# Attention on 32-row tiles of TensorE, its operands stacked by 0/1 products on the engine, with a new order of steps

## The chip, the cores and the metric

The kernel runs as one program on the 8 cores of one Trainium2 chip. Each core takes 4 of the 32 sequences (1024 tokens) and nothing passes between cores. The metric is the device time of the slowest core, in microseconds (us); the median of the runs shown counts.

## The reference

One layer: a layer norm without weights, then attention and a mixture of experts on the same normed tokens, both added to the input. D = 128, 16 heads of 8 elements, sequences of 256, 32 experts of 64 hidden elements in 4 groups (the 2 best groups stay, then the 4 best experts), and one shared expert of 128.

```python
xn = _layernorm(x, axis=-1)
# attention
q = (xn @ Wq.T + bq).reshape(B, L, H, hd); k = ...; v = ...
q = _apply_rope(q, cos, sin); k = _apply_rope(k, cos, sin)
scores = jnp.einsum('bqhd,bkhd->bhqk', q, k) / np.sqrt(hd)
attn = jax.nn.softmax(scores, axis=-1)
out = jnp.einsum('bhqk,bkhd->bqhd', attn, v).reshape(B, L, D) @ Wo.T + bo
# experts
topk_idx, topk_w = _route(tokens, router_weight, router_bias)
hidden_vals = jax.nn.silu(tokens @ gate_w.T) * (tokens @ up_w.T)      # each of 32 experts
mixed = (sel * topk_w).sum(1)                                          # 4 of 32 count
shared = (silu(x @ shared_gate_w.T) * (x @ shared_up_w.T)) @ shared_down_w.T
x = x + out + mixed + shared
```

All is float32. Where the kernel uses the faster form fp32r, it splits each operand into a rounded part and the rest and sums three products (part 1 by part 1, part 2 by part 1, part 1 by part 2).

## The kernel before

**Tokens.** A core's 1024 tokens are two halves of 512 (i = 0, 1). They are normed, transposed and split (`xs`), then `project(i, n)` makes the keys (n = 0) and queries (n = 1), each straight and with halves swapped for the rotation; `values_in` makes values and router logits. VectorE rotates half 0 (`rope`), ScalarE and GpSimd half 1 (`keep_late`, `rope_late`).

**Attention operands.** The products of a score have 8 elements by 3 parts, 24 rows. Before, the 24 rows of each of four heads lie in one stack of 96 rows. The queries of a head stand in its own 24 rows with zeros in the other heads' (`QM`, cleared at the start and copied), so that a product over 96 rows gives one head. The stacks are made by DMA alone: `spill_out(i, n)` writes the parts to DRAM, `load_k` and `load_q` read them back in the stacked order. A row 96 (`LMROW`) holds minus the row maximum on the query side, and 1 on the key side.

**Attention work.** 16 units u (4 sequences by 4 head groups) of four steps, one head a step. `maxima(s)` (L517): two products of 128 queries by 256 keys into one bank, reduced by VectorE (L964). `turn_max` (L552) transposes the maxima of a unit, `negate` negates them and writes them by DMA from ScalarE's queue into row 96. `scores(k)` (L530) is one product of 512 columns with the maximum in it, 8 steps behind (`BACK`); ScalarE takes the exponential (L711); `values` (L546) multiplies by V, a head per 32 columns of the array, summed over two key blocks, with a 1 in V for the sum. `keep_out`, `turn_out` (L558), `divide`, `turn_back` (L563) and `project_out` (L568) finish two head groups, then a sequence.

**Experts.** 34 units m (2 halves by a shared expert and 16 pairs of routed ones): `gate` and `up`, three products of 512 columns each (L448 to L450), tanh on ScalarE (L725), `gated` (L994) and `times_up` (L1000) on VectorE, `weighted` on GpSimd (L817) by the routing weights, spread over partitions by DMA (`spread`, L377), and `down` (L606), a plain float32 product that adds up in one bank. `split_expert` splits an expert's weights on ScalarE (L656) and GpSimd (L796); the third chunk of them is loaded into the place of the second (`load_experts(2)`).

**Order.** It is written by hand: all engines walk through the same `STEPS`. `half(s)` gives a step half an expert unit (gate or up); the first units stand at steps -3 to 2. `warm` puts products without use on TensorE. VectorE does the routing of half 0 (`route`, ten parts) before the steps and that of half 1 within them. Small results share one bank `MB`: each use waits until the one before it has been read (`misc_done`, `misc_used`).

Of the kernel before, what the change touches and what calls it, by code (L numbers as in the profile page):

```python
# [6 lines left out]
F32 = mybir.dt.float32  # L7
# [25 lines left out]
NH = NA // 2  # L33
NB = T // L
QB = L // P
PARTS = 3
STACK = 32 * PARTS
LMROW = STACK

# [3 lines left out]
C_COS, C_SIN, C_ID, C_SMALL = 0, L, 2 * L, 2 * L + P  # L43
# [5 lines left out]
BACK = 8  # L49
PVLAG = 2  # L50

FIRST_HALVES = {-3: 0, -2: 1, -1: 2, 2: 3}
PAUSE = 6
QM_SLOTS = 2 * GROUPS
WIDE_SLOTS = 2
WARM_ROUTING = 12, 7
WARM_STEPS = {4: 6, 8: 6}
WARM = 7
ROUTE_PARTS = 10
ROUTE_GATE = 7  # L60
ROUTING = 19
ROUTE_STEP = 6
SPLIT_LEAD = 3
CHUNK_WAIT = 1
Y_WAIT = 7
CHAIN = 6
# [3 lines left out]
def constants():  # L70
# [6 lines left out]

    dim = np.tile(np.repeat(np.arange(HD), GROUPS), GH)
# [5 lines left out]
    return np.concatenate([cos, sin, np.eye(P, dtype=np.float32), np.tile(small, (P, 1))], axis=1)  # L84


def program(nc, x, moe_w, attn_w, wo_w, biases, router_b, table, out):
    B = x.shape[0]
    NTOK = B * L
    NT = NTOK // T  # L90
    NTB = NTOK // P
    assert NT == 2 and x.shape[1] == L and x.shape[2] == D
    AU = B * GROUPS
    ASTEPS = 4 * AU
    MU = NT * KINDS
    x_rows = x.rearrange("b l d -> (b l) d")
    out_rows = out.rearrange("b l d -> (b l) d")

    def blocks_of(ap, r0, n):
        return ap[r0:r0 + n, :].rearrange("(a p) c -> p a c", p=P)  # L100

    DOWN_LAG = 3
    last_step = ASTEPS - 1 + BACK + PVLAG + 6
    last_moe = 2 * (MU - 1 + DOWN_LAG) + 1 + PAUSE - len(FIRST_HALVES)
    STEPS = range(min(FIRST_HALVES), max(last_step, last_moe) + 4)  # L110

    NONE = -100

    def half(s):
        return s - PAUSE + len(FIRST_HALVES) if s >= PAUSE else FIRST_HALVES.get(s, NONE)

    def turns_at(s):

        q, uses = half(s), []
        uses += [("w", i) for i in range(NT) if W_STEPS[i] == s]  # L120
        if s % 4 == 0 and 1 <= s // 4 <= AU:
            uses.append(("max", s // 4 - 1))
        c, r = divmod(s - (8 + BACK + PVLAG), 8)
        if r == 1 and 0 <= c < AU // 2:
            uses.append(("out", c))
        c, r = divmod(s - (8 + BACK + PVLAG) - 3, 8)
        if c % 2 == 1 and r == 0 and 0 <= c < AU // 2:
            uses.append(("back", c // 2))
        c, r = divmod(s - (8 + BACK + PVLAG) - 4, 8)
        if c % 2 == 1 and r == 0 and 0 <= c < AU // 2:  # L130
            uses.append(("wo", c // 2))
        for i in range(NT):
            if q == 2 * ((i + 1) * KINDS - 1 + DOWN_LAG) + (3 if i == NT - 1 else Y_WAIT):
                uses.append(("y", i))
        return uses

    W_STEPS = (-1, 31)

    LOGITS_IN = [-(-NA * (i + 1) // 3) for i in range(NT)]

    def expert_split_at(q):

        e = q // 2 + SPLIT_LEAD
        if q % 2 == 0 and CHUNKS[1] <= e < CHUNKS[2] and q // 2 >= 2:
            return e

        e -= CHUNK_WAIT
        return e if q % 2 == 0 and CHUNKS[2] <= e < KINDS else None

    LAST_Y = ("y", NT - 1)  # L150
    misc = {}
    step_of = {}
    for s in STEPS:
        for use in turns_at(s):
            step_of[use] = s

            if use != LAST_Y:
                misc[use] = len(misc)
    assert len(misc) == NT + AU + AU // 2 + 2 * B + NT - 1

    with ExitStack() as stack:
# [6 lines left out]
        bank = [stack.enter_context(nc.psum_tensor(f"bank{n}", [P, T], F32)) for n in range(8)]  # L168
        GB, UB, MXB, SB, PVB, YB, MB = bank[0], bank[1], bank[2], bank[3:5], bank[5], bank[6], bank[7]

        bank_of_max = lambda s: bank[2 + s % 4] if s < BACK else MXB


        XB, QKB, VB = bank[0:2], bank[2:6], (bank[6], bank[7], bank[0])
# [3 lines left out]
        tab = sb("tab", [P, C_END])  # L178
        bias = sb("bias", [P, BEND])
# [4 lines left out]
        stage = sb("stage", [P, 2, max(b - a for a, b in zip(CHUNKS[1:], CHUNKS[2:])), 128])  # L184
# [5 lines left out]
        eps = sb("eps", [P, 1])  # L190
        tmpa = sb("tmpa", [P, NTB])
# [4 lines left out]

        PT = sb("PT", [P, 4, T])
        ropea, ropeb = (PT[:, 0, :], PT[:, 2, :]), (PT[:, 1, :], PT[:, 3, :])
        ropesum = ropea

        late = PT
        qk1 = sb("qk1", [P, 2, T], F32R)
        qk2 = sb("qk2", [P, 2, T], F32R)
        QM = sb("QM", [P, QM_SLOTS, GH, L], F32R)
        KS = [sb(f"KS{b}", [P, GROUPS, L], F32R) for b in range(B)]
        V = sb("V", [P, NTB, HEADS, 32])
        MX = sb("MX", [P, 2, GH, QB])
        NM = sb("NM", [GH * QB, 2, P], F32R)
        OT = sb("OT", [P, 2, L])
        rs = sb("rs", [P, QB, 8])  # L210
        ON = sb("ON", [P, QB, HEADS, HD])
        OTn = sb("OTn", [P, L])

        chain = sb("chain", [P, CHAIN, T])
# [107 lines left out]
        def _(sp):  # L324
            def load_experts(c):

                a, b = CHUNKS[c], CHUNKS[c + 1]
                if c == 2:
                    sp.wait_ge(w2_done, splits_before(a))
# [75 lines left out]
            for s in STEPS:  # L405
                q = half(s)
                for i in range(NT):
                    if s == W_STEPS[i]:
                        keep_weights(i)
# [700 lines left out]
```

## Time and profile before

| | us |
|---|---|
| median of three runs | 208.1 (207.25 to 208.51) |
| span of the profiled execution, slowest core | 205.7 |
| spans of the eight cores | 201.4 to 205.7 |
| busy: TensorE products | 169.3 (82%) |
| busy: VectorE | 134.8 (66%) |
| busy: ScalarE | 82.9 (40%) |
| busy: GpSimd | 71.1 (35%) |

The span runs from the first to the last instruction of the core. The median is 2.4 us above it. PE is TensorE (products), PEld its weight loads, DVE is VectorE, ACT ScalarE, POOL GpSimd, SP SyncE, and a q behind a name means its queue. Products overlap in TensorE, so the time that one takes is the distance of its start from the next one's, not the duration in its row.

### The profile page before, as it was taken

How to read it: one execution, taken by the hardware profiler on the slowest of the kernel's cores; microseconds unless marked ns; L12 is line 12 of the kernel's file. 1: busy time of each engine (PE TensorE's matmuls, PEld its weight loads, DVE VectorE, ACT ScalarE, POOL GpSimd, SP SyncE). 2: the span in 40 equal slices, each digit the busy share in tenths (PEclk: the TensorE clock that was granted, in tenths of full speed). 3: DMA queues.
4: the chain of work that ended last, by engine and by line, in shares of the span. 5: the costliest groups of instructions: out<-in, count | busy, mean ns of one | idle time of the engine just before them, and what ended most of it. 6: DMA issues, size and time to landing. Idle time of an engine off the chain costs nothing.

```text
span 205.7 us, 3749 instructions; the slowest of 8 cores (201.4 to 205.7 us)
## 1 busy us (share of the span) xinstructions
PE 169.3 (82%) x940; PEld 112.6 (55%) x940; DVE 134.8 (66%) x324; ACT 82.9 (40%) x167; POOL 71.1 (35%) x62
## 2 busy tenths in 40 slices
PE   0069982601969999987899999999999999999993
PEld 0056972501856656653576565656657666665522
DVE  3458999500697988894976667667676677654512
ACT  0056570301023554624455554373344445436440
POOL 8232571352033453142574322132224322332200
PEclk9999998755696999999999999999999999999999
DMA  4866932422595328694254032123133031230001
GB/s 94 246 171 242 273 79 95 151 88 73 132 204 122 105 102 270 184 190 112 69 116 103 13 104 67 39 77 107 55 100 100 6 102 43 65 104 1 0 0 54
DMA packets 13924, 21.88 MB, mean 106 GB/s; under 512 B 1584, under 2 KB 6960, under 8 KB 13680
## 3 DMA queue, kind: packets, MB, share of 16 engines
q1 hardware_dynamic: 12832, 20.96, 37.6%
q10 hardware_dynamic: 1072, 0.69, 1.5%
q8 instruction: 9, 0.15, 0.3%
q14 instruction: 11, 0.09, 0.2%
HBM read 16.19 MB, written 3.80 MB: 97 GB/s over the span
## 4 chain that ended last, share of the span: by engine, by line
PE 62%; DMA 22%; SPq 5%; DVE 4%; issue 3%; ACT 1%; POOL 1%; ACTq 0%; DVEq 0%; POOLq 0%
PE bank L606 13%; PE bank L517 9%; DMA spill<-qk 8%; PE bank L546 8%; PE bank L448 7%; PE bank L449 7%; PE bank L530 7%; PE bank L450 6%; DMA woT<-wo_w 6%; DMA stage<-moe_w 6%; SPq L337 2%; PE bank L558 2%; DMA QM<-spill 2%; SPq L331 1%; DVE PT L870 1%
## 5 line engine op out<-in xcount | busy, mean ns | idle before, releaser
L817 POOL TENSOR_TENSOR chain<-chain,WB 128x512 f32<-128x512 f32 x31 | 39.7, 1283 | 73.4 <-DVE chain L1000 59.9
L964 DVE TENSOR_REDUCE MX<-bank 128x2 f32<-128x512 f32 x64 | 43.9, 689 | 25.0 <-PE bank L517 24.5
L517 PE MATMUL bank<-KS,QM 96*128 96x256 f32 x128 | 41.1, 406 | 14.4 <-DMA QM<-spill 10.8
L711 ACT ACTIVATE PT<-bank 128x512 f32<-128x512 f32 x64 | 38.0, 594 | 29.0 <-PE bank L530 29.0
L517 PEld LDWEIGHTS bank<-KS,QM 96*128 96x128 f32 x128 | 22.5, 198 | 40.6 <-issue 40.3
L994 DVE SCALAR_TENSOR_TENSOR chain<-chain,bank 128x512 f32<-128x512 f32 x34 | 23.3, 684 | 23.3 <-ACT chain L725 23.1
L606 PE MATMUL bank<-chain,wd 128*128 128x512 f32 x68 | 35.6, 605 | 0.0
L725 ACT ACTIVATE chain<-bank 128x512 f32<-128x512 f32 x34 | 20.3, 596 | 35.3 <-PE bank L450 35.3
L448 PE MATMUL bank<-xs,wm 128*128 128x512 f32 x68 | 29.2, 430 | 4.3 <-DVE chain L994 3.6
L449 PE MATMUL bank<-xs,wm 128*128 128x512 f32 x68 | 27.5, 405 | 0.0
L450 PE MATMUL bank<-xs,wm 128*128 128x512 f32 x68 | 27.3, 402 | 0.0
L530 PE MATMUL bank<-QM,KS 97*128 97x512 f32 x64 | 26.0, 407 | 1.3 <-ACT PT L711 1.3
L1000 DVE SCALAR_TENSOR_TENSOR chain<-chain,bank 128x512 f32<-128x512 f32 x34 | 23.3, 685 | 3.9 <-PE bank L450 2.1
L444 PE MATMUL bank<-tab 128*128 128x128 f32 x76 | 12.1, 326 | 12.0 <-DMA tab<-table 12.0
L546 PE MATMUL bank<-PT,V 128*32 128x256 f32 x256 | 20.5, 391 | 0.0
L444 PEld LDWEIGHTS bank<-tab 128*128 128x128 f32 x76 | 12.0, 242 | 12.3 <-issue 12.0
L448 PEld LDWEIGHTS bank<-xs,wm 128*128 128x128 f32 x68 | 13.2, 193 | 6.8 <-issue 6.8
L796 POOL TENSOR_TENSOR wm<-stage,wm 128x256 fp32r<-128x256 f32 x12 | 8.8, 732 | 21.7 <-ACT wm L656 21.6
L530 PEld LDWEIGHTS bank<-QM,KS 97*128 97x128 f32 x64 | 12.2, 190 | 5.1 <-issue 2.4
L450 PEld LDWEIGHTS bank<-xs,wm 128*128 128x128 f32 x68 | 13.2, 194 | 3.0
L606 PEld LDWEIGHTS bank<-chain,wd 128*128 128x128 f32 x68 | 11.6, 195 | 4.2 <-issue 1.1
L449 PEld LDWEIGHTS bank<-xs,wm 128*128 128x128 f32 x68 | 13.4, 198 | 0.8 <-issue 0.7
(104 smaller groups left out, 167.5 us busy)
## 6 DMA issues: line engine op xcount, KB each, us to landing
WB<-wide SPq DMA_DIRECT2D x32, 256.0 KB, 4.1
spill<-qk SPq DMA_DIRECT2D x12, 256.0 KB
stage<-moe_w SPq DMA_DIRECT2D x2, 768.0 KB, 13.6
QM<-QM SPq DMA_DIRECT2D x1, 1536.0 KB, 9.4
KS<-spill SPq DMA_DIRECT2D x4, 384.0 KB, 11.1
QM<-spill SPq DMA_DIRECT2D x16, 96.0 KB
wd<-moe_w SPq DMA_DIRECT2D x1, 1088.0 KB, 14.6
WB<-moe_w SPq DMA_DIRECT2D x1, 640.0 KB, 11.3
```

The costliest lines, as they stand in the source:

```text
L444: pe.matmul(MB[:, 0:P], ident, ident, start=True, stop=True)
L448: pe.matmul(out, w1, x1, start=start, stop=False)
L449: pe.matmul(out, w2, x1, start=False, stop=False)
L450: return pe.matmul(out, w1, x2, start=False, stop=stop)
L517: last = pe.matmul(bank_of_max(s)[:, q * L:(q + 1) * L], QM[0:STACK, u % QM_SLOTS, h, q * P:(q + 1) * P], KS[b][0:STACK, g, :], start=True ...
L530: pe.matmul(SB[k % 2][:, :], KS[b][0:LMROW + 1, g, kb * P:(kb + 1) * P], QM[0:LMROW + 1, u % QM_SLOTS, 2 * hp:2 * hp + 2, :].rearrange("p ...
L546: last = pe.matmul(PVB[32 * j:32 * j + 32, (g % 2) * L:(g % 2 + 1) * L], V[:, b * QB + kb, GH * g + j, :], PT[:, k % 4, e * L:(e + 1) * L] ...
L606: pe.matmul(YB[:, :], wd[:, e], chain[:, m % CHAIN, :], start=(e == 0), stop=(e == KINDS - 1)).then_inc(d_done, 1)
L711: act.activation(PT[:, k % 4, :], SB[k % 2][:, :], ACT.Exp, scale=1.0 / float(np.sqrt(np.float32(HD)))).then_inc(p_done, 1)
L817: pool.tensor_tensor(chain[:, m % CHAIN, :], chain[:, m % CHAIN, :], WB[:, w % WIDE_SLOTS, r % 2, :], ALU.mult).then_inc(c_done, 1)
L964: v.tensor_reduce(MX[:, u % 2, h, :], bank_of_max(s)[:, :].rearrange("p (q c) -> p q c", q=QB), AX.X, ALU.max).then_inc(mx_used, 1)
L994: v.scalar_tensor_tensor(ch, ch, 1.0, GB[:, :], ALU.add, ALU.mult).then_inc(a_done, 1)
```

## The change

**Operands.** `Q4` and `K4` hold each head of a group in its own 32 partitions: 24 rows and, at row 24, the maximum (queries) or 1 (keys). No zeros are needed. Half 0's stacks are made on TensorE by `stack_up(n)`: eight products of 32 rows by a 0/1 matrix `sel` (built by GpSimd) into four banks, copied by ScalarE in two pieces of 1024 columns (`keep_stack`); the 1 of row 24 comes in as the bias. Half 1 still goes through DRAM, in its own steps (`spill_out` at 5 and 9, `load_stack` at 7 and 11, 12 DMAs each).

**Attention.** A step now takes a pair of heads: 32 pairs. `attention(p, k)` issues eight products of 256 columns, alternating between the maxima of pair p and the scores of pair k = p - 5, each over 24 or 25 rows. The four of a round lie in four row tiles and write to four banks (`MSB`). One VectorE reduction and one exponential now read 1024 columns. The maxima and the scores have one buffer each, where maxima had one and at first four, and scores two. The maxima's place in `MX` is widened to 128 columns with zeros. Their write into the stack goes through SyncE's queue (`put_max`, two DMAs a unit). `values(u)` takes all of a head group at once, 16 instructions, into `MB`, and `keep_out`, `turn_out` and `divide` work by head group.

**Experts.** A step holds a whole unit: gate ahead of the attention's products, up behind, at steps -2 to 36 without 1, 3, 5, 7 and 9. The weighting starts at step 4, `down` a step later, at most two a step. The chain has 11 slots (6 before), the spread weights three (2). Half 1's shared expert comes last. All of `stage` has its own place, so the third chunk is loaded at the start.

**Start and rest.** x and the output are laid out by partition on the host; the identity comes in a DMA of its own; ScalarE's tables are loaded ahead of their use by two activations without use; the rotation's second product and sum go through PSUM. Routing works on four blocks an instruction instead of two by two. The `warm` calls within the steps are gone. Each expert unit's instructions are as before.

```diff
-BACK = 8
-PVLAG = 2
-FIRST_HALVES = {-3: 0, -2: 1, -1: 2, 2: 3}
-WIDE_SLOTS = 2
-CHAIN = 6
+BACK = 5
+UNITS_AHEAD = 2
+UNIT_SKIPS = (1, 3, 5, 7, 9)
+WEIGH_FROM = 4
+TURN_WEIGHTS = 0, 13
+WIDE_SLOTS = 3
+CHAIN = 11
...
+            def load_stack(n):
+                sp.wait_ge(spilled[n], 32)
+                place = (K4, Q4)[n]
+                for h in range(GH):
+                    for t, part in enumerate(((0, 0, 1), (0, 1, 0))[n]):
+                        r = QUAD * h + HD * t
+                        sp.dma_start(raw(place[r:r + HD, :, T:2 * T]),
+                                     spill[n, part].rearrange("(g h d) c -> h d g c", g=GROUPS, h=GH)[h]).then_inc(stack_in[n], 16)
+            def put_max(u):
+                b, g = divmod(u, GROUPS)
+                sp.wait_ge(misc_used, misc["max", u] + 1)
+                for q in range(QB):
+                    c = b * L + q * P
+                    sp.dma_start(raw(Q4[MROW:P:QUAD, g, c:c + P]), raw(NM[q * GH:(q + 1) * GH, u % 2, :])).then_inc(m_in[u % 2], 16)
...
+            def stack_up(n):
+                if n == 0:
+                    pe.wait_ge(late_done, 4)
+                    pe.wait_ge(sel_set, 6)
+                wait(pe, stack_kept, 2 * n)
+                pe.wait_ge(qk2_done, n + 1)
+                for part, src in ((2 * n, qk1), (2 * n + 1, qk2)):
+                    for g in range(GROUPS):
+                        r = QUAD * g
+                        last = pe.matmul(MSB[:, g, :], sel[r:r + QUAD, part].rearrange("p h t d -> p (h t d)"), src[r:r + QUAD, n, :],
+                                         start=(part % 2 == 0), stop=(part % 2 == 1))
+                last.then_inc(stack_done, 1)
...
+                for n in range(QB):
+                    for e in range(2):
+                        if p is not None:
+                            r = QUAD * (2 * hp + e)
+                            c = b * L
+                            most = pe.matmul(MSB[:, e, n * L:(n + 1) * L], Q4[r:r + ROWS, g, c + n * P:c + (n + 1) * P],
+                                             K4[r:r + ROWS, g, c:c + L], start=True, stop=True)
+                        if k is not None:
+                            r = QUAD * (2 * hk + e)
+                            c = bk * L
+                            score = pe.matmul(MSB[:, 2 + e, n * L:(n + 1) * L], K4[r:r + ROWS + 1, gk, c + n * P:c + (n + 1) * P],
+                                              Q4[r:r + ROWS + 1, gk, c:c + L], start=True, stop=True)
...
             for s in STEPS:
+                m = unit_at.get(s)
+                for use in uses_before(s):
                     turn(use, TURNS[use[0]])
+                if m is not None:
+                    gate(m)
+                p = s if 0 <= s < PSTEPS else None
+                k = s - BACK if 0 <= s - BACK < PSTEPS else None
+                attention(p, k)
+                for use in uses_between(s):
+                    turn(use, values)
+                if m is not None:
+                    up(m)
+                if s < 0:
+                    stack_up(s + 2)
+                for m in downs_at(s):
                     down(m)
+                for use in uses_after(s):
+                    turn(use, TURNS[use[0]])
```

`attention` waits ahead of its products for the last pair's maxima to be reduced (`mx_used`) and for the last pair's exponential (`p_done`), and in every second step for the maxima of the unit in the stack (`m_in`). VectorE walks a step as: divide, a part of the routing (steps 3 to 12), gated, maxima, times_up. The maxima of unit u are turned at step 2u + 2, its scores taken at 2u + 5 and 2u + 6, its values at 2u + 7, turned at 2u + 8; `turn_back` and `project_out` stand at steps 17, 25, 33 and 39.

## Rows read from the trace of the kernel before

**Rows 1.** The page: busy time by engine, granted clock in 40 slices

```profile
PE 169.3 (82%) x940; PEld 112.6 (55%) x940; DVE 134.8 (66%) x324; ACT 82.9 (40%) x167; POOL 71.1 (35%) x62
...
PEclk9999998755696999999999999999999999999999
```

**Rows 2.** Windows: stretch, length, busy us (instructions) of PE, PEld, DVE, ACT, POOL, clock, DMA share, GB/s

```profile
51.00:62.00 11.00, 9.03 (x51) 8.06 (x51) 8.96 (x15) 1.17 (x3) 2.00 (x2) 0.81 0.75 166
83.00:98.00 15.00, 12.80 (x75) 7.84 (x71) 11.28 (x38) 6.12 (x14) 4.61 (x5) 1.00 0.68 154
106.50:170.20 63.70, 63.70 (x375) 40.63 (x378) 43.45 (x71) 30.13 (x62) 19.44 (x16) 1.00 0.26 71
```

**Rows 3.** Chain of waits: start, length in us, what it was

```profile
30.28 16.69 DMA spill<-qk
...
106.50 0.57 PE bank L546 x8
...
170.19 0.57 PE bank L546 x8
```

**Rows 4.** Timeline of TensorE: start, us to the end of the last, instruction

```profile
101.73 0.39 PE L530 MATMUL bank<-QM,KS 97*128 97x512 f32 x1
102.06 0.64 PE L546 MATMUL bank<-PT,V 128*32 128x256 f32 x8
102.63 0.50 PE L517 MATMUL bank<-KS,QM 96*128 96x256 f32 x2
102.97 0.40 PE L448 MATMUL bank<-xs,wm 128*128 128x512 f32 x1
103.20 0.39 PE L449 MATMUL bank<-xs,wm 128*128 128x512 f32 x1
...
103.88 1.02 PE L606 MATMUL bank<-chain,wd 128*128 128x512 f32 x2
...
104.98 0.39 PE L448 MATMUL bank<-xs,wm 128*128 128x512 f32 x1
```

**Rows 5.** Groups by form: busy us, mean ns of one, idle before

```profile
L964 DVE TENSOR_REDUCE MX<-bank 128x2 f32<-128x512 f32 x64 | 43.9, 689 | 25.0 <-PE bank L517 24.5
L711 ACT ACTIVATE PT<-bank 128x512 f32<-128x512 f32 x64 | 38.0, 594 | 29.0 <-PE bank L530 29.0
L994 DVE SCALAR_TENSOR_TENSOR chain<-chain,bank 128x512 f32<-128x512 f32 x34 | 23.3, 684 | 23.3 <-ACT chain L725 23.1
L989 DVE TENSOR_TENSOR x_all<-bank,x_all 128x256 f32<-128x256 f32 x4 | 1.7, 418 | 0.2 <-DVE x_all L986 0.2
```

**Rows 6.** Groups by form: weight loads and transposes of TensorE

```profile
L517 PEld LDWEIGHTS bank<-KS,QM 96*128 96x128 f32 x128 | 22.5, 198 | 40.6 <-issue 40.3
L546 PEld LDWEIGHTS bank<-PT,V 128*32 128x32 f32 x256 | 5.0, 108 | 9.8 <-issue 9.8
```

**Rows 7.** Timeline of ScalarE and VectorE ahead of the steps

```profile
10.58 1.28 ACT L738 ACT_TABLE_LOAD   x1 [10.58 <-DVE var L1025]
...
26.78 2.54 ACT L681 ACTIVATE PT<-bank,bias 128x512 f32<-128x512 f32 x4
...
25.76 0.30 DVE L926 TENSOR_SCALAR sc<-sc 128x64 f32<-128x64 f32 x2 [0.21 <-ACT sc L692]
...
37.35 0.36 DVE L957 SCALAR_TENSOR_TENSOR wgt<-wgt,wsum 128x64 f32<-128x64 f32 x2
...
51.16 0.69 DVE L964 TENSOR_REDUCE MX<-bank 128x2 f32<-128x512 f32 x1 [10.88 <-PE bank L517]
```

**Rows 8.** Timeline of SyncE's queue: issues, us that the group took

```profile
25.08 9.90 SPq L337 DMA_DIRECT2D spill<-qk  x6
...
55.68 3.45 SPq L352 DMA_DIRECT2D QM<-spill  x4
```

**Rows 9.** Timeline of the end: last values, last sum

```profile
197.95 0.64 PE L546 MATMUL bank<-PT,V 128*32 128x256 f32 x8
...
203.05 0.42 DVE L989 TENSOR_TENSOR x_all<-bank,x_all 128x256 f32<-128x256 f32 x1 [0.17 <-DVE x_all L986]
```

More of the change, by code:

```diff
@@ L110, in program @@
[L110 to L134, printed above, removed]
-        return uses
@@ L137, in program @@
[L137 to L150, printed above, removed]
+    NTB = x.shape[1]
+    NT = NTB // NA
+    B = NTB // QB
+    NTOK = NTB * P
+    assert NT == 2 and x.shape[0] == P and x.shape[2] == D
@@ L427, in _ @@
-                m = (q - 3) // 2
-                if q % 2 == 1 and 0 <= m < MU and m % KINDS and pair_of(m) % 2 and spreads < NT * PAIRS // 2:
+                        if i == 0:
+                            for w in range(WIDE_SLOTS):
+                                spread(w)
+                            spreads = WIDE_SLOTS
+                for n in range(2):
+                    if s == 5 + 4 * n:
+                        spill_out(n)
+                    if s == 7 + 4 * n:
+                        load_stack(n)
@@ L429, in _ @@
+                done = sum(1 for m in range(MU) if 0 <= weigh_step[m] < s)
+                while spreads < NT * PAIRS // 2 and 2 * (spreads - WIDE_SLOTS + 1) <= done and s > TURN_WEIGHTS[2 * spreads // PAIRS] + 1:
                     spread(spreads)
@@ L575, in turn_y @@
                 return last
-            TURNS = {"w": weights, "max": turn_max, "out": turn_out, "back": turn_back, "wo": project_out, "y": turn_y}
+            TURNS = {"w": weights, "max": turn_max, "pv": values, "out": turn_out, "back": turn_back, "wo": project_out, "y": turn_y}
             def first(m, kind, out, done):
-                i, e = divmod(m, KINDS)
+                i, e = ORDER[m]
                 if i == 0 and (e == 0 or e >= CHUNKS[1]):
@@ L1065, in _ @@
                     if kind == "wo":
[L1066 removed]
+                        add((kind, n), n * QB, QB)
                     if kind == "y":
[L1068 removed]
+                        add((kind, n), n * NA, NA)
+                if 0 <= s - ROUTE_FROM < ROUTE_PARTS:
+                    route(1, s - ROUTE_FROM)
+                m = unit_at.get(s)
+                if s >= 0 and m is not None:
+                    gated(m)
+                if 0 <= s < PSTEPS:
+                    maxima(s)
+                if s >= 0 and m is not None:
+                    times_up(m)
+            add_last()
 def kernel(L0_attn_x, L0_attn_Wq, L0_attn_bq, L0_attn_Wk, L0_attn_bk, L0_attn_Wv, L0_attn_bv, L0_attn_Wo, L0_attn_bo,
```

721 lines of the change are left out of this document (342 added, 379 removed).

## The prediction

> **What bounds the kernel now.** I read the busy shares and the clock by slices first [rows 1]: TensorE has products for 82% of the span, and its granted clock falls in slices 6 to 12, from about 31 to 67 us. So there are two regimes. The windows [rows 2] set them apart: from 106.5 to 170.2 us TensorE is busy for all 63.7 us at the full clock while VectorE works 43.45, so TensorE's own work sets the pace; from 51 to 62 it is busy 9.03 of 11 at 0.81 of the clock. The chain of waits names what holds the start [rows 3]: 16.69 us for the spilled stacks to land, after which the queries still have to come back, until the first reduction of maxima on VectorE at 51.16 [rows 7]. In the window from 83 to 98 TensorE loses another 2.2 us [rows 2].
>
> **The pace of the dense stretch, as it is.** In [rows 3] the first and the last of 16 groups of values stand 63.69 us apart, 15 intervals of 4.246, each holding one expert unit and two heads. I rebuild it from the distances of starts in [rows 4]. A 512-column fp32r product takes 0.23 (L448 to L449), six of a unit 1.37. From L606 to the next L448 there are 1.10 for `down` and two maxima products. A column of the fp32 product costs twice one of fp32r, so `down` is four times 0.215, 0.86, and a 256-column maxima product 0.12. Eight instructions of values take 0.57 to the next start; if one by one they would be 8 x 0.215 / 2 = 0.86 even at the price of half a `down` instruction, so the column tiles do run side by side. Around them I read 0.33 - 0.23 = 0.10 before (L530 to L546), 0.34 - 0.24 = 0.10 behind (L517 to L448), and some 0.1 within. I take 0.15 for each change between whole-array and tiled products. Interval: 1.37 + 0.86 + maxima 0.48 + scores 0.46 + values 0.57 + 0.2 + small transposes and output projection 0.26 = 4.20, against 4.246 measured. The terms hold.
>
> **The dense stretch after.** Per step, one expert unit and one pair, the same work as an interval. Expert products stay 1.37 + 0.86. The small transposes stay 0.26. Values: 16 instructions every second step, 2 x 0.43 plus a little, 1.0, so 0.50 a step, with one more change every second step, 0.08. Two changes around the attention group, 0.30. The group itself is eight 256-column products in four row tiles. The trace has no row tile. Lower bound: all four of a round run as one, two rounds of 0.12, 0.24. Upper bound of the likely range: they queue as L517 does, 8 x 0.12 = 0.96. The weight loads speak for something between: a load of 128 columns is in its row for 198 ns, one of 32 for 108 [rows 6], so 96 columns cost 0.09 and 128 about 0.12, as much as 256 columns of product at fp32r. The change needs eight full loads where an interval had four for maxima and two for scores. The nearest row for tiles is L546, whose loads and products overlap; it is nearer to the lower bound, but its loads are narrow. I take 0.48: two rounds, each of a load and a stream that don't hide each other. Sum: 1.37 + 0.86 + 0.26 + 0.50 + 0.08 + 0.30 + 0.48 = 3.85, 0.40 less than 4.246.
>
> The Trainium skill, "TensorEngine Tiling (Array Packing)", Key Properties, says that a change of tiling mode drains the engine; the gaps of 0.10 to 0.15 around L546 agree, and the sum counts two and a half of them a step where an interval had two. The Trainium skill, "TensorE: Matmul & The Clock Gate", Part 3, gives a speedup of 3.07 for four row tiles of 512 columns; by it the group would be an estimated 0.31 and the time 4.6 us lower than mine, between the forecast and the second rival.
>
> **What must keep up.** VectorE in a step: `gated` and `times_up` 0.68 each and a reduction of 1024. From 256 to 512 columns a VectorE operation grows from 418 to about 690 ns [rows 5], so 1024 cost 0.69 + 0.54 = 1.23. With half a `divide` (0.25) that is 2.84, below 3.85; in steps 3 to 12 a routing part comes on top, 0.95 to 1.1 each, since ten parts and one `gated` took 25.76 to 37.7 [rows 7]. So steps 10 to 12 are near 4.0. ScalarE: the exponential of 512 is 0.594 [rows 5], of 1024 at most twice that; tanh and the copies about 1.2. GpSimd was busy 19.44 of 63.7 us for the same 15 units of weighting [rows 2], 1.3 a step, and a split of an expert comes on top for 14 steps. Neither sets the pace. The single maxima buffer must be read before the next group. From the end of a gate: tanh 0.6, gated 0.68, reduction 1.23, four handovers of 0.1 give 2.9, while TensorE takes 3.4 (without values) to its next group. It fits by 0.5, which is thin.
>
> **The start.** Half 1's keys and queries are in SBUF at 29.3 before (L681) [rows 7]. The table load of 1.28 at 10.58 leaves the path, and the rest of the norm is no longer held by GpSimd's split of the attention weights; a second table load goes the same way, and the rotation's sum reads PSUM. I put the gain at 3 us, so `stack_up(0)` runs at 26 to 27 (0.6 to 1.9 for eight 512-column products), two copies of 1.0 follow to 29. `stack_up(1)` stands behind `up(1)`, which waits for `gated(0)` and `times_up(0)`, which stand among the routing parts: 31, with its copies 33 to 34. The DMA of [rows 3] is off this path. But VectorE first finishes the routing, which before took 12 us from 25.76 to 37.7; with two more expert operations and 3 us earlier that is about 36. The first reduction comes at 36.5 instead of 51.16. What the removed wait uncovers is VectorE's routing, and it costs about 2.5 of the 17 us.
>
> **Steps 0 to 9.** One buffer of maxima, so each step is a serial chain, and TensorE waits. A pair of steps, even with an expert unit, odd without: gate and tanh 1.4 (2.0 at 1.2 GHz, where a product takes twice as long; the window from 51 to 62 is between the two levels [rows 2]), gated 0.68, reduction 1.23, times_up 0.68, routing 0.95, reduction 1.23, handovers 0.4: 6.5, a little less for the first two, which have no routing. Five pairs give 30. Step 10 starts at 35 + 30 = 65. Before, at 65 us, five expert units had their gates and five and a half pairs their maxima; now it is seven and ten.
>
> **The sum.** 65. Steps 10 to 12: 12. Steps 13 to 31: 19 x 3.85 = 73.2. `MB` is one chain: `turn_back` stands right behind `turn_out` and waits for `divide` (0.75), the next maxima transpose behind `project_out` waits for an addition (0.6), the routing weights and y wait 0.7 each: 4.1 within these steps. Steps 32 to 36, scores alone: 5 x 3.6 = 18 and 1.3 of `MB`. Values in step 37 end 1.3 later: 174.9. The rest goes by [rows 9]: from 198.6, the end of L546, to the span's end 205.7 are 7.1; one more `down` and smaller pieces make 7.7. That is 182.6. The third chunk of expert weights has its place from the start, so the 2.2 us of 83 to 98 do not come back.
>
> **SyncE's queue.** `load_stack` issues 12 DMAs. Four of `load_q` took 3.45 us [rows 8], so 12 take 10.4, and `put_max` waits behind them, as do the spreads. A spill issue took 9.90 / 6 = 1.65. The maxima have three steps, 11.5 us, until their scores. Load at step 7, next maxima at step 8, needed at step 11: it just fits, with a landing of 2 to 4 us, or it doesn't by up to 3, twice. I take 1.5 in all, between 0 and 6. Span 184.1. The median stood 2.4 above the span: 186.5 us.
>
> **Rivals.**
> - *The row tiles queue.* Loads of 128 columns at fp32r come one by one (0.12 each). For: [rows 6]. Against: L546 overlaps. The group costs 0.96: 0.48 x 22 steps + 0.24 x 5 = 11.8 more, 198.3 us. Chance 0.18.
> - *The row tiles are as fast as the streams.* 0.24 a group: 0.24 x 27 = 6.5 less, 180 us. For: L546. Chance 0.12.
> - *SyncE's queue is late.* The two blocks of stack loads, the spills before them and the spreads behind hold the maxima by 4 to 5 us each, and half 1's weights after them: 195. Against: three steps of lead. Chance 0.06.
> - *The changes of mode eat the gain of the dense stretch and the early steps run at the low clock throughout.* 0.30 becomes 0.7 a step, 11, and ten steps lose 1 each: 207, no change. Chance 0.05.
> - *Slower.* A row tile's load can't be hidden behind the product before it in its own tile, nor beside other tiles' products: eight times load and stream, 8 x (0.12 + 0.12) = 1.9, that is 1.44 more over 22 steps and 0.72 over 5: 222 us. It decides from where the group passes 0.48 + 21.6 / 24.5 = 1.36. For: the gap behind the values in [rows 4] is such an exposed load. Against: after L546's one change its sixteen loads cost nothing. The Trainium skill, "TensorE: Matmul & The Clock Gate", Part 3, says that a load overlaps products in flight only in another row group, and the second round of a group reuses the first one's. Chance 0.09.
>
> **How the numbers follow.** My forecast, 186.5 us, has a chance of 0.50, with its own range 180 to 194. 1% is about what a measurement of this kernel can tell from no change. Faster by over 1% holds the forecast and the first three rivals, 0.86; within 1%, 0.05; slower, 0.09. The range goes from the fast tiles with the start another 5 us better, 175, to the queued tiles with a late SyncE, 203; what is outside is the last two rivals and part of the tails, under 0.2.
>
> **What would show it.** Right: first reduction at 35 to 38 us, step 10 at 62 to 68, starts of successive gates 3.7 to 4.0 apart at full clock, eight products of a group within 0.4 to 0.6, TensorE without gaps from there on. Wrong: reductions of 1024 over 1.3 us and TensorE waiting for them in the dense stretch; `m_in` waits on TensorE at steps 11 or 15; row tile products 0.12 apart or more; a low clock after 70 us.

## The result, and the profile after

The changed kernel's median is 205.18 us (199.64 to 206.07, six runs), the kernel before took 208.22 in the same comparison. In four of the six runs two cores of one die ran at 0.81 of the TensorE clock and ended some 7 us after the rest, so the comparison rests on the two others, 199.64 and 201.0, and every time below is likewise the median of the runs without such a die. The ratio is 0.9627 (95% interval 0.9571 to 0.9682), the time about 200.3 us. Forecast were 186.5. The kernel is faster, by a little over a third of what was forecast (7.9 of 21.7 us).

The cores of the profiled run; all that follows is read on core 0 unless it says otherwise:

```profile
core 0: 196.7 us, clock 0.919
...
core 6: 202.9 us, clock 0.807
...
die 0 (median of its cores): 196.8 us, clock 0.919
die 1 (median of its cores): 200.5 us, clock 0.852
```

The first reductions on VectorE, its timeline on core 0 (start, us, engine, instruction, in brackets the idle time and its releaser):

```profile
33.29 1.22 DVE L956 TENSOR_REDUCE MX<-MSB 128x4 f32<-128x1024 f32 x1
34.42 0.68 DVE L991 SCALAR_TENSOR_TENSOR chain<-chain,UB 128x512 f32<-128x512 f32 x1
35.55 1.23 DVE L956 TENSOR_REDUCE MX<-MSB 128x4 f32<-128x1024 f32 x1 [0.45 <-PE MSB L530]
41.56 0.69 DVE L985 SCALAR_TENSOR_TENSOR chain<-chain,GB 128x512 f32<-128x512 f32 x1 [4.79 <-ACT chain L729]
42.17 1.22 DVE L956 TENSOR_REDUCE MX<-MSB 128x4 f32<-128x1024 f32 x1
...
44.33 1.18 DVE L899 TENSOR_TENSOR sfc<-sc,rbias 128x128 f32<-128x128 f32 x1
45.44 1.21 DVE L956 TENSOR_REDUCE MX<-MSB 128x4 f32<-128x1024 f32 x1
...
49.94 1.22 DVE L956 TENSOR_REDUCE MX<-MSB 128x4 f32<-128x1024 f32 x1
```

The first one comes at 33.29 where it was 51.16 [rows 7]. That is 17.9 us less, but it sets the slowest core of before against core 0 of after. Over the eight cores the first reduction came at 46.0 to 51.2 us before and at 31.7 to 35.9 now, so by the medians (49.3 and 33.0) the start gave 16 us. The cores of one execution differ by 4 us in it, which matters wherever two kernels are compared by the time of one event on one core. In the third step VectorE idles 4.79 us for a tanh. ScalarE's timeline on core 0 says why:

```profile
34.52 0.61 ACT L674 ACTIVATE qk<-PT 128x512 fp32r<-128x512 f32 x1
40.20 0.63 ACT L674 ACTIVATE qk<-PT 128x512 fp32r<-128x512 f32 x1 [5.06 <-POOL PT L814]
40.73 0.25 ACT L693 ACTIVATE NM<-MB 8x128 fp32r<-8x128 f32 x1
40.89 0.57 ACT L729 ACTIVATE chain<-GB 128x512 f32<-128x512 f32 x1
```

The rounding of half 1's queries stands in step 1 and waits for GpSimd; the negation of the maxima and the tanh of step 2 are queued behind it.

TensorE on core 0 in the windows (length, busy us of PE, PEld, DVE, ACT, POOL, clock, DMA share, GB/s):

```profile
30.00:50.00 20.00, 12.13 (x42) 6.91 (x42) 12.54 (x36) 4.97 (x11) 10.29 (x9) 0.54 0.44 88
50.00:70.00 20.00, 16.84 (x102) 7.81 (x101) 14.07 (x34) 8.52 (x15) 6.00 (x6) 0.86 0.53 121
...
110.00:163.00 53.00, 47.54 (x334) 27.61 (x334) 34.41 (x53) 24.73 (x40) 15.34 (x12) 1.00 0.25 66
```

Where TensorE was busy for 63.7 of 63.7 us [rows 2], it now has 47.54 of 53. It is no longer the only bound of that stretch. What holds it is in its chain of waits there, core 0 (start, length, what):

```profile
99.16 0.86 PE YB L612 x2
100.02 0.23 PE MB L561 x2
...
100.42 0.68 DVE chain L991
101.10 0.13 DVE rs L963
...
101.32 0.24 DVE ON L965
...
101.69 0.41 PE MB L566 x2
...
107.62 0.46 PE MB L573 x4
...
108.24 0.43 DVE x_all L973
...
108.92 0.30 PE MB L557
```

The products of one attention group and the whole-array ones around it, TensorE's timeline on core 0:

```profile
134.23 0.40 PE L436 MATMUL GB<-xs,wm 128*128 128x512 f32 x1
134.56 0.38 PE L530 MATMUL MSB<-K,Q 24*128 24x256 f32 x1
134.56 0.38 PE L535 MATMUL MSB<-Q,K 25*128 25x256 f32 x1
134.56 0.38 PE L530 MATMUL MSB<-K,Q 24*128 24x256 f32 x1
134.56 0.38 PE L535 MATMUL MSB<-Q,K 25*128 25x256 f32 x1
134.78 0.28 PE L530 MATMUL MSB<-K,Q 24*128 24x256 f32 x1
134.78 0.28 PE L535 MATMUL MSB<-Q,K 25*128 25x256 f32 x1
...
134.99 0.50 PE L434 MATMUL UB<-xs,wm 128*128 128x512 f32 x1
135.34 0.39 PE L435 MATMUL UB<-xs,wm 128*128 128x512 f32 x1
```

Four products start together, the next four 0.22 us later, and the next whole-array product 0.21 after that: 0.43 for the group. Entering costs 0.10 (0.33 from L436 instead of 0.23) and leaving 0.12 (0.35 to L435).

The stretches by the starts of reductions on core 0, forecast beside measured:

| stretch | forecast | measured | difference |
|---|---|---|---|
| to the first reduction | 36.5 | 33.3 | -3.2 |
| reduction of step 0 to that of step 10 | 30.5 | 40.4 (73.7 - 33.3) | +9.9 |
| step 10 to step 31 | 85.5 | 91.2 (164.9 - 73.7) | +5.7 |
| step 31 to the end of the span | 31.6 | 31.8 (196.7 - 164.9) | +0.2 |

The last row of the forecast holds the 1.5 us for SyncE's queue, which the prediction adds at its end.

A pair of steps without a projection, y or weights takes 7.6 us (forecast 7.7), one with an output projection 10.6 or 12.3, with y 9.4, with the routing weights 9.3. The 12.3 (steps 16 and 17) holds a fall of the clock, again on core 0:

```profile
104.00:106.00 2.00, 2.00 (x15) 0.97 (x6) 1.54 (x2) 0.91 (x2) 0.00 (x0) 0.50 0.00 0
```

The granted clock was 0.50 there, the lower of its two levels. On cores 1, 3, 4 and 5, whose clock did not fall in that pair, the same pair took 10.7 us, and steps 10 to 31 took 89.7 to 90.3. So 1.6 of the 5.7 us in the table's third row are the clock's.

### The profile page after: what moved, and what is told of

Its sections match the earlier page's. It is cut to its first block, busy times and chain, and to the rows that moved or that the text cites. A ratio compares the mean times of both kernels' runs of the same rounds, so it can differ in the third digit from the quotient of the medians.

```text
span 202.9 us, 3508 instructions; the slowest of 8 cores (195.8 to 202.9 us)
## 1 busy us (share of the span) xinstructions
PE 169.0 (83%) x958; PEld 98.4 (48%) x958; DVE 120.2 (59%) x266; ACT 86.8 (43%) x149; POOL 67.9 (33%) x70
## 4 chain that ended last, share of the span: by engine, by line
PE 71%; DVE 10%; issue 9%; ACT 4%; DMA 2%; POOL 2%; DVEq 1%; ACTq 0%; POOLq 0%
PE YB L612 17%; PE MB L551 8%; PE UB L434 7%; PE MSB L530 6%; PE GB L434 5%; PE GB L436 4%; PE GB L435 4%; PE UB L436 4%; PE UB L435 4%; DMA x_all<-x 2%; DVE MX L956 2%; PE MB L557 2%; ACT chain L729 2%; PE MB L561 2%; PE MSB L535 1%
## 5 line engine op out<-in xcount | busy, mean ns | idle before, releaser
L985 DVE SCALAR_TENSOR_TENSOR chain<-chain,GB 128x512 f32<-128x512 f32 x34 | 23.3, 686 | 52.8 <-ACT chain L729 52.8
L612 PE MATMUL YB<-chain,wd 128*128 128x512 f32 x68 | 42.2, 716 | 0.0
L956 DVE TENSOR_REDUCE MX<-MSB 128x4 f32<-128x1024 f32 x32 | 39.0, 1218 | 0.5 <-PE MSB L530 0.5
L716 ACT ACTIVATE PT<-MSB 128x1024 f32<-128x1024 f32 x32 | 32.8, 1024 | 7.7 <-PE MSB L535 7.5
L729 ACT ACTIVATE chain<-GB 128x512 f32<-128x512 f32 x34 | 20.3, 597 | 35.7 <-PE GB L436 35.6
L991 DVE SCALAR_TENSOR_TENSOR chain<-chain,UB 128x512 f32<-128x512 f32 x34 | 23.2, 682 | 4.2 <-PE UB L436 3.8
L530 PE MATMUL MSB<-K,Q 24*128 24x256 f32 x128 | 19.0, 378 | 4.8 <-DVE MX L956 3.9
L551 PE MATMUL MB<-PT,V 128*9 128x256 f32 x256 | 19.2, 425 | 1.3 <-DVE ON L965 1.3
L434 PE MATMUL UB<-xs,wm 128*128 128x512 f32 x34 | 19.1, 563 | 0.6 <-DVE chain L991 0.6
L434 PE MATMUL GB<-xs,wm 128*128 128x512 f32 x34 | 18.6, 547 | 0.6 <-DVE chain L985 0.6
L535 PE MATMUL MSB<-Q,K 25*128 25x256 f32 x128 | 17.9, 359 | 0.0
L436 PE MATMUL UB<-xs,wm 128*128 128x512 f32 x34 | 15.3, 451 | 0.0
L435 PE MATMUL UB<-xs,wm 128*128 128x512 f32 x34 | 15.3, 450 | 0.0
L436 PE MATMUL GB<-xs,wm 128*128 128x512 f32 x34 | 15.0, 441 | 0.0
L435 PE MATMUL GB<-xs,wm 128*128 128x512 f32 x34 | 15.0, 440 | 0.0
L434 PEld LDWEIGHTS UB<-xs,wm 128*128 128x128 f32 x34 | 7.2, 213 | 10.6 <-issue 8.1
```

Of the source, the lines that this page charges most:

```text
L434: pe.matmul(out, w1, x1, start=start, stop=False)
L435: pe.matmul(out, w2, x1, start=False, stop=False)
L436: return pe.matmul(out, w1, x2, start=False, stop=stop)
L530: most = pe.matmul(MSB[:, e, n * L:(n + 1) * L], Q4[r:r + ROWS, g, c + n * P:c + (n + 1) * P], K4[r:r + ROWS, g, c:c + L], start=True, sto ...
L551: last = pe.matmul(MB[QUAD * j:QUAD * j + HV, 0:L], V[:, b * QB + kb, GH * g + j, :], PT[:, u % 2, j // 2, c:c + L], start=(kb == 0), stop ...
L612: pe.matmul(YB[:, :], wd[:, e], chain[:, m % CHAIN, :], start=(m == 0 or m == LAST_OF[0] + 1), stop=(m in LAST_OF)).then_inc(d_done, 1)
```

## The experiments

All are timed against the kernel before. The changed kernel stands at 200.3 us, a ratio of 0.963. The kernel before itself stood at 206.2 to 208.2 us beside the changed kernel and the experiments, so differences of 1 to 2 us between two experiments are better read from the ratios, and often from neither.

**e1_warm: the clock of the early steps.**

```diff
+WARM_STEPS = {1: 5, 2: 5, 3: 8, 4: 8, 5: 3, 6: 4}
+                if s in WARM_STEPS:
+                    wait(pe, misc_used, sum(len(uses_before(r) + uses_between(r) + uses_after(r)) for r in STEPS if r < s))
+                    warm(WARM_STEPS[s])
```

> The changed kernel with products without use ahead of steps 1 to 6 (5, 5, 8, 8, 3 and 4 of them), where TensorE sat idle waiting for VectorE's reductions. Theory A (what was lost against the forecast in steps 0 to 9 is mostly TensorE at 1.2 GHz): the granted clock stays at the full level through 36 to 56 us, two down products of step 5 take 1.7 us instead of 3.6, and step 10 starts about 5 us earlier; total about 5 us less than the changed kernel's fast runs of 199.6 to 201.0, near 195.5. Rival (these steps are a chain of VectorE and ScalarE, and TensorE's clock lies beside it): the clock rises and the total moves by less than 1.5 us.

199.51 us, ratio 0.963 (0.956 to 0.971). The windows of core 0 show the clock where it was meant to be:

```profile
30.00:50.00 20.00, 15.40 (x104) 11.17 (x97) 13.41 (x41) 5.96 (x11) 10.33 (x9) 1.00 0.40 84
```

1.00 instead of 0.54. From the first reduction to that of step 10 it took 38.9 us instead of 40.4, and the total fell by 0.8 us with an interval that holds the changed kernel's. The two `down` units of step 5, which took 3.73 us at the low clock, now take half of that:

```profile
52.34 1.98 PE L613 MATMUL YB<-chain,wd 128*128 128x512 f32 x4
```

Behind them stand eight products without use (1.05 us), so part of what the clock gave was paid for it. With that price in it, the low clock explains some 1.5 us of the 9.9 lost in steps 0 to 9, and not most of them.

**e2_act: ScalarE's order.**

```diff
-                if s in (0, 1):
-                    round_qk(1, s)
+                if s in (0, 2):
+                    round_qk(1, s // 2)
```

> The changed kernel with ScalarE's rounding of half 1's queries moved from step 1 to step 2, behind the tanh of that step. In the changed kernel it waited 5.07 us for GpSimd's rotation, and the maxima's negation and the tanh of unit 3 stood behind it. Theory (ScalarE's order costs): the gated operation of step 2 comes 2.5 to 4 us earlier and the total falls by 2 to 4 us, near 197.5. Rival (the wait only moves, since VectorE and the stacks are late anyway, or comes back in the low clock): under 1 us.

198.58 us, ratio 0.956 (0.948 to 0.964). The third reduction came at 38.2 instead of 42.2 on core 0, the eleventh at 70.8 instead of 73.7, but 1.9 us of both differences is the first reduction, which happened to come at 31.4 instead of 33.3. Counted from the first reduction, the third came 6.8 us later instead of 8.9, and over the eight cores the eleventh came 37.9 us later instead of 41.0 (medians). The wait was on the path of these steps. The total fell by 1.7 us, by the ratios 1.3; the intervals overlap, so that size is not certain.

**e3_mb and e6_max: the places in MB.** The first moves the maxima's turn behind the attention products and the output projection apart from its neighbours; the second only the maxima.

```diff
-        if s % 2 == 0 and 1 <= s // 2 <= AU:
-            uses.append(("max", s // 2 - 1))
...
+        uses = [("pv", u) for u in range(AU) if PV_STEP(u) == s]
+        if s % 2 == 0 and 1 <= s // 2 <= AU:
+            uses.append(("max", s // 2 - 1))
...
-    BACK_STEP = [PV_STEP(4 * b + 3) + 4 for b in range(B - 1)] + [PV_STEP(AU - 1) + 2]
+    BACK_STEP = [PV_STEP(4 * b + 3) + 2 for b in range(B)]
+    WO_STEP = [s + 2 for s in BACK_STEP[:-1]] + BACK_STEP[-1:]
```

The last three lines are in e3_mb alone, where `turn_back` stands at the end of its step.

> The changed kernel with other places in the shared bank MB: the maxima are turned behind the products of attention instead of ahead of the gate, turn_back stands at the end of the step of the next values, project_out two steps later, so that no use follows right behind one that is still being read. Theory (the chains through MB cost 3 us at each output projection and nearly 2 at the routing weights and at y): the intervals between reductions that hold an output projection fall from 10.6 to about 8.5 us per two steps, and the total falls by 6 to 8 us, near 193. Rival (TensorE's work fills these steps, the waits only show it): under 1.5 us less.

> Only the first part of the rearrangement of MB: the maxima are turned behind the products of attention instead of ahead of the gate, the output projection stays where the changed kernel has it. Theory: ahead of the gate this turn makes gate, tanh and gated wait for the reduction of the step before, so the steps up to 13 gain most (some 6 us by the intervals of the full rearrangement), and the wait for the read of weights, y and output projection ahead of a turn (0.6 to 1.1 us each, five times) goes too; total 190 to 193. Rival (most of the 14 us came from the output projection): total above 195.

e3_mb 186.25 us, ratio 0.897 (0.889 to 0.905); e6_max 189.31, 0.921 (0.909 to 0.933). No other edit gave as much: 14.0 us from the order of uses of one bank, 9 (by the ratios) to 11 (by the medians) of them by the maxima's turn alone. In e3_mb on core 0 the reductions of steps 0 to 10 span 35.9 us instead of 40.4, and those of 10 to 31 81.3 instead of 91.2. TensorE's dense stretch is nearly closed again:

```profile
110.00:149.00 39.00, 37.47 (x272) 21.72 (x274) 28.03 (x45) 19.09 (x32) 12.85 (x10) 1.00 0.26 76
```

**e13_div_only: VectorE's order.** In the changed kernel, `divide` comes behind `times_up`.

```diff
                 for kind, n in uses_after(s - 1):
-                    if kind == "out":
-                        divide(n)
                     if kind == "wo":
...
                 if 0 <= s < PSTEPS:
                     maxima(s)
+                for kind, n in uses_after(s):
+                    if kind == "out":
+                        divide(n)
                 if s >= 0 and m is not None:
                     times_up(m)
```

> The changed kernel with nothing but VectorE's divide ahead of times_up. The first turn_back and the values of every unit wait for divide, which in the changed kernel comes 0.7 us later behind times_up. Theory: 0.3 us in each of 13 pairs and 0.7 at each of three output projections, 4 to 6 us less than 200.3, near 195. Rival (the maxima turned ahead of the gate and the read of values take over the wait): under 2 us.

197.04 us, the mean of the two runs that count, against 207.26 before: a ratio of 0.951, with no interval. That is 3.3 us less than the changed kernel by the times and 2.5 by the ratios, less than expected, and too near the rival's 2 us to exclude it by the total. The rows decide better. On core 0 the pairs fall from 7.6 to 7.1 where nothing else uses MB, and one pair, of steps 10 and 11, grows from 8.8 to 10.8. There VectorE, which now takes `divide` ahead of `times_up`, waits for the turn of the outputs behind two `down` products at the low clock (granted clock 0.50 from 74 to 76 us), and `times_up` and the next reduction wait with it:

```profile
76.94 0.21 DVE L963 RECIPROCAL rs<-MB 128x8 f32<-128x8 f32 x1 [1.93 <-PE MB L561]
77.42 0.69 DVE L991 SCALAR_TENSOR_TENSOR chain<-chain,UB 128x512 f32<-128x512 f32 x1
```

**e7_mb_act, e9_actq, e10_div: what becomes the bound next.** Each adds one edit to the one before: e3_mb and e2_act together; `put_max` on ScalarE's queue instead of SyncE's; `divide` ahead.

```diff
-                for kind, n in uses_between(s):
-                    if kind == "max":
-                        put_max(n)
...
                     (negate if kind == "max" else keep_out)(n)
+                    if kind == "max":
+                        put_max(n)
```

> The rearrangement of MB together with ScalarE's rounding of half 1's queries a step later. Alone they gave 14 and about 1.5 us. If they concern different waits they add up: 184 to 185. If the gate no longer stands behind the turned maxima the tanh can be late without cost, and the total stays at 186.

> The rearrangement of MB and of ScalarE's rounding, and the maxima written into the stack from ScalarE's queue, as before the change, instead of SyncE's. In the run without this the first write of maxima stood behind six spreads and landed at 47.3 us, the fourth behind the twelve stack loads and landed at 70.0, and TensorE waited for both. Theory (SyncE's queue now sets steps 5 and 11): the step of the first scores comes 3 to 4 us earlier and step 11 some 2 us earlier, total 180 to 182 against 184.8. Rival (VectorE's routing and TensorE's low clock take its place, and ScalarE's 1.2 us an issue pair costs in every second step): within 1 us of 184.8, or above.

> The run before with VectorE's divide ahead of times_up in its step. In the dense stretch of the changed kernel the values product waited 0.2 to 0.4 us for divide in ten of its steps, since VectorE took it behind 1.22 us of reduction and 0.68 of times_up. Theory (this wait closes the two-step cycle of 7.6 us): the cycle falls to 7.3, 3 to 4 us in all over 13 pairs, 177 to 178. Rival (VectorE itself or the weight path sets 7.6): no change within 1 us.

184.53 us, ratio 0.897 (0.887 to 0.907); 184.34, 0.891 (0.882 to 0.901); 179.73, 0.870 (0.862 to 0.877). e7_mb_act has the ratio of e3_mb, so whether the two edits add up is not shown. On core 0 the first pair fell from 8.4 to 5.1 us and that of steps 4 and 5 grew from 8.2 to 11.1. Its chain there shows two landings that the changed kernel did not wait for:

```profile
41.34 5.92 DMA Q<-NM
48.21 3.71 PE YB L613 x4
...
62.55 7.42 DMA Q<-NM
```

The first maxima (2 KB a DMA) land 5.9 us after their issue behind six spreads, the fourth 7.4 us behind twelve stack loads. On ScalarE's queue the second wait goes (the reduction of step 11 comes at 70.2 instead of 72.4 on core 0), the first stays:

```profile
40.11 5.87 DMA Q<-NM
```

So the first is not SyncE's order alone. In both kernels the DMA engines were full throughout this wait (share 1.00 and 0.99 in its windows), which fits transfers that share them; this was not tried. The total changed by 0.2 us, by the ratios 1.1, inside the noise. `divide` then gave 4.6 us, more than it gave alone, and pairs of 7.0 to 7.6.

**e12_div_skips: work into the idle steps.**

```diff
-UNIT_SKIPS = (1, 3, 5, 7, 9)
+UNIT_SKIPS = (1, 3, 5)
```

> The run with divide ahead, and expert units in steps 7 and 9 too, which leaves 1, 3 and 5 without one; the units end two steps earlier. If TensorE idles in steps 7 and 9 (VectorE's routing sets them), two units of 2.2 us go into idle time there and the end comes up to 4 us earlier, and the full clock is held sooner. Rival: VectorE is full in these steps (routing part, reduction, gated and times_up make 3.6 us), so they get longer by what the end gains: within 1 us of the run with divide ahead.

178.60 us, ratio 0.863 (0.856 to 0.870), the fastest of all. Against e10_div (179.73) the difference is within the intervals: steps 5 to 10 grow from 17.8 to 23.3 us on core 0 and the end takes most of that back, as the rival had it. On core 0 TensorE is busy without a gap in its dense stretch:

```profile
110.00:160.00 50.00, 50.00 (x357) 29.01 (x356) 35.45 (x57) 23.90 (x44) 17.83 (x14) 1.00 0.23 60
```

**e14_skips_warm and e8_mb_act_warm: the clock once more.** The products without use of e1_warm in the kernel of e12_div_skips, and before that in the kernel of e7_mb_act.

> The kernel of e12_div_skips with the products without use ahead of steps 1 to 6. In e12_div_skips TensorE stood at half clock from 36 to 54 us and two pairs of down products took 3.7 us in its chain at step 5. If the clock is on the path now: two down products of step 5 in 1.7 us, total 1.5 to 2.5 us less, 176 to 177. If VectorE's routing, 10 us later in the chain, takes it all back: within 0.8 us of 178.6.

182.1 us, the mean of the two runs that count, and not faster. The chain shows the products without use themselves on the path (core 0):

```profile
33.92 2.48 PE MB L421 x10
```

e8_mb_act_warm was expected to gain 2 to 4 us over e7_mb_act if TensorE's time counted in the early steps, or nothing. It took 184.72 us, ratio 0.895 (0.886 to 0.904), so nothing; two groups of ten of these products (2.48 and 2.43 us) stand in its chain on core 0. In both kernels the clock was bought at its own price. What a full clock for nothing would give stays open.

**e4_rows, e5_serial, e11_div_serial, e15_two_tiles: what the row tiles give.** e4_rows and e15_two_tiles swap the loops over key blocks and heads, so that the first four products of a group are in two tiles and the last four in the two others; e5_serial and e11_div_serial also take the maxima's head pairs in the other order, so that a step's eight products use two tiles in all, the first four issued in one and the last four in the other.

```diff
-                for n in range(QB):
-                    for e in range(2):
+                for e in range(2):
+                    for n in range(QB):
```

```diff
-                            r = QUAD * (2 * hp + e)
+                            r = QUAD * (2 * (1 - hp) + e)
```

The second edit has its counterpart in `place` of VectorE's `maxima`.

> The changed kernel with the eight products of an attention group in another order: the two key blocks of one head's maxima and one head's scores first, then those of the other head, so that only two row tiles are in use at a time instead of four. If the four tiles run side by side (theory), the group grows from 0.43 us to about 0.85, and with the steps bound by TensorE the total rises by 0.3 to 0.4 us times 27 steps, 8 to 11 us, to about 210. If the weight loads or the banks serialise them anyway, or two tiles suffice because the next loads hide, the total stays within 2 us.

> The changed kernel with the two head pairs of a unit taken in the other order for the maxima, so that maxima and scores of a step use the same two row tiles, and with each tile's four products issued one after the other: one row tile at a time. Two tiles (the run before) cost nothing. Theory (products in one tile follow each other at 0.11 us, other tiles run beside them; the 0.43 us of a group is what two tiles need): the group takes 0.86 us, 0.43 more in each of the 22 steps with both and 0.2 in others, so some 9 to 11 us where TensorE sets the pace, less where it waits for the shared bank MB; total 205 to 210. Rival (the group is bound by something that all orders share): within 2 us of 200.

> The run before with one row tile at a time, as in the earlier run of that name. There the total rose by only 1 to 3 us, and the two-step cycle stayed at 7.6, which I read as the wait for divide hiding the longer group in every second step. Theory: with that wait gone the group's extra 0.14 to 0.2 us shows in both steps of a pair, 0.3 to 0.4 us a pair, 4 to 5 us more than the run before. Rival (one tile at a time is nearly as fast in itself): under 1.5 us more.

> The kernel of e10_div with the order of e4_rows: the products of two row tiles first, then those of the other two. One tile at a time cost 7.2 us over e10_div. If products of one tile follow each other at 0.11 us and only other tiles run beside them, two tiles at a time lie between: 2 to 4 us more, 182 to 184. If TensorE takes later instructions ahead, so that the order within a group does not matter: within 1 us of 179.7.

| kernel | edit to | us | ratio (95% interval) |
|---|---|---|---|
| e4_rows | changed kernel | 200.53 | 0.967 (0.959 to 0.974) |
| e5_serial | changed kernel | 201.75 | 0.978 (0.967 to 0.989) |
| e10_div | | 179.73 | 0.870 (0.862 to 0.877) |
| e15_two_tiles | e10_div | 180.84 | 0.874 (0.869 to 0.880) |
| e11_div_serial | e10_div | 186.94 | 0.901 (0.892 to 0.911) |

The order within a group costs nothing that these runs can tell; in e15_two_tiles the first four products still start together. With two tiles only, TensorE's timeline in e11_div_serial reads (core 0):

```profile
125.60 0.40 PE L520 MATMUL MSB<-K,Q 24*128 24x256 f32 x2
125.82 0.30 PE L525 MATMUL MSB<-Q,K 25*128 25x256 f32 x2
125.94 0.30 PE L520 MATMUL MSB<-K,Q 24*128 24x256 f32 x2
126.06 0.29 PE L525 MATMUL MSB<-Q,K 25*128 25x256 f32 x2
126.28 1.05 PE L541 MATMUL MB<-PT,V 128*9 128x256 f32 x16
```

0.68 us from the group's start to the values, against 0.44 in e10_div. The expectations spoke of one tile at a time, and that did not happen: both L520 products of a round start ahead of the first L525, though the kernel issues them in turn, so in these runs the two tiles ran side by side in spite of the order of issue. e11_div_serial costs 7.2 us over e10_div, or 0.23 a step. In the changed kernel the same edit cost 1.4 us by the times and 3 by the ratios, with intervals that touch. There TensorE waited for `divide` in the steps with values, and the longer group filled the wait: the pair stays at 7.6 us in e5_serial, where it grows from 7.0 to 7.5 in e11_div_serial. So four row tiles instead of two are worth some 7 us, and the changed kernel did not collect most of it. No run has the group on a single tile.

## Why the prediction was wrong

**The step that failed is the sum's sentence on `MB`.** It priced the shared bank at 0.75 and 0.6 us for each projection and 0.7 for weights and y, 4.1 us to step 31 and 1.3 behind it. The pairs with a projection took 3.0 us at the full clock above the others, those with y or weights 1.7 to 1.8, of which 0.67 and 0.45 are products: two of each make 7.3 us of waiting to step 31. Two things are missing in it. `divide` was priced as if VectorE were free, though it stands behind a reduction of 1.22 and `times_up` of 0.68. And the maxima's turn stands ahead of the gate, so every read that is late holds gate, tanh, gated and the next reduction too. e3_mb recovers 14.0 us by order alone and lands at 186.25. That this is the forecast's 186.5 is luck: on core 0 its start is 3.3 us better than forecast, its steps 0 to 9 are 5.4 longer and its steps 10 to 31 are 4.2 shorter.

**Steps 0 to 9 were sized too short.** 40.4 us instead of 30.5. The mechanism, a serial chain through one buffer of maxima, was right: e1_warm shows that TensorE's speed was a small part of what held it. Four terms were short, and what each cost alone does not add up to the whole. The gate waits for the reduction because of the maxima's turn (4.5 us of the 9.9 go in e3_mb). ScalarE's rounding waits 5.06 us for GpSimd, an in-order wait that I had not followed into the steps (the first pair takes 6.8 us instead of 8.9 in e2_act). Two `down` units in step 5 take 3.73 us at the low clock, which I had not put in this chain. And the routing parts were priced from [rows 7], where GpSimd does not work beside them. Within the steps three of their operations take 1.18, 1.33 and 1.27 us (L899, L919, L926), where the same lines took 0.29 for half 0. Each stands beside one of GpSimd's weighting operations and ends within 0.15 us of it:

```profile
60.09 1.28 POOL L819 TENSOR_TENSOR chain<-chain,WB 128x512 f32<-128x512 f32 x1 [5.55 <-DVE chain L991]
60.19 1.33 DVE L919 SCALAR_TENSOR_TENSOR sfc<-rank,sfc 128x128 f32<-128x128 f32 x1
```

That is 2.9 us of VectorE's time in this chain; no run moved GpSimd's work, so what it cost in the total is not shown.

**The start was better than forecast**, 33.3 for 36.5, and the DMA path did leave it. Routing on VectorE took the wait's place, as said, but it ended some 3 us earlier. All eight cores came before 36.5.

**The dense pair was right by size, and not quite by make-up.** 7.6 for 7.7. The group takes 0.43, for which I had 0.48, the changes around it 0.22 for 0.30; in their place stood a wait of 0.2 to 0.4 for `divide`, which I had not seen. With it gone the pair is 7.0 to 7.2, so that 7.6 met 7.7 is partly luck. The reduction of 1024 took 1.22 us (forecast 1.23) and the exponential 1.02.

**SyncE's queue** was priced too high in time of issue: twelve stack loads took 4.22 us (keys) and 4.96 (queries), not 10.4, and no maxima were late in the changed kernel. In e7_mb_act, with TensorE earlier, they were: a price on a path that was still covered. On some cores of e3_mb and e6_max a landing of maxima (6.2 to 9.2 us) stands in the chain too.

**The rivals.** Queued row tiles: refuted, the four start together and are worth 7 us over two tiles. The measured 200.3 us is near this rival's 198.3, but by another mechanism. Fast row tiles: the streams do not reach 0.24 a group; 0.43 fits two rounds each of a load and a stream, which no run took apart. The slower case (1.9 us a group) is refuted by the same rows. The fourth rival had the low clock right, 0.50 on core 0 from 32 to 54 us, but not its price: 1.5 us instead of 10, and 0.22 a step for the changes instead of 0.7. None of the rivals was what happened.

## What to carry to other kernels

When small results share a buffer that one engine fills and two others read, price each use by the place of its reader in that reader's queue, not by the reader's own duration, and keep a use that waits for the last step away from the instruction that starts the next one. Here that order was worth 14 us, and VectorE's order some 3 alone and 4.6 once the other waits were gone. A faster unit (four row tiles instead of two) only shows its worth once such waits are gone: the same edit cost 1 to 3 us before and 7.2 after.

## What the runs showed of the hardware

Row tiles: eight products of 24 or 25 rows by 256 columns in four tiles and four banks took 0.43 us, in two tiles 0.68, and four of one round start within 0.01 us. Going from whole-array products to them and back cost 0.10 and 0.12 us. The order in which the eight stand within the group changed nothing measurable, and the starts do not follow it. The Trainium skill, "TensorE: Matmul & The Clock Gate", Part 3, describes such overlap of different row groups; here the four of a round overlapped as it says, and the second round began 0.22 us behind the first, twice the 0.11 of its stream. The estimate that the prediction made from its factor was 0.31 us a group; measured was 0.43.

Writes of maxima, 2 KB each, took 5.9 and 7.4 us to land when larger transfers (six of 256 KB, twelve of 64 KB) had just been issued. VectorE operations of 128 columns with two operands took 1.18 to 1.33 us beside a GpSimd operation of 1.28, and 0.29 without one.
